# Score matmuls of a whole chunk in one visit, with four product tiles and an earlier exponential

**Profiler page.** How to read it: one execution, slowest core, us unless ns; L and a number is a source line. 1 busy time by engine, 2 the same in 40 slices (tenths; PEclk the granted TensorE clock), 3 DMA queues, 4 the chain that set the end, 5 groups by cost and what they waited for, 6 DMA issues and landing times.

```text
span 1163.6 us, 14431 instructions; the slowest of 8 cores (1161.8 to 1163.6 us)
## 1 busy us (share of the span) xinstructions
PE 1130.9 (97%) x5376; PEld 510.5 (44%) x5376; DVE 641.3 (55%) x597; ACT 268.3 (23%) x292; POOL 85.6 (7%) x170
## 2 busy tenths in 40 slices
PE   4899999999999999999999999999999999999997
PEld 2444444444444444444444444444444444444443
DVE  5623222267647674676466557656673656355565
ACT  4643333311122112211211121122112211121111
POOL 1010000000000000000000000000000000000000
PEclk9999999999999999999999999999999999999999
DMA  9464222243333333343333333343332225554613
GB/s 247 117 153 83 37 37 37 29 82 62 74 55 73 55 73 56 63 73 60 65 67 55 73 55 73 60 76 56 63 71 39 37 37 118 86 101 83 100 39 109
DMA packets 36436, 85.17 MB, mean 73 GB/s; under 512 B 5520, under 2 KB 5648, under 8 KB 36368
## 3 DMA queue, kind: packets, MB, share of 16 engines
q0 software_dynamic: 23040, 41.95, 25.5%
q1 hardware_dynamic: 13328, 42.29, 13.4%
HBM read 117.52 MB, written 8.65 MB: 108 GB/s over the span
## 4 chain that ended last, share of the span: by engine, by line
PE 95%; DMA 3%; DVE 1%; issue 1%; ACT 0%; POOL 0%; SPq 0%; DVEq 0%; ACTq 0%; POOLq 0%
PE slot L311 80%; PE slot L273 14%; DMA ring<-w 2%; PE aux L283 1%; DMA xt<-x 1%; PE aux L265 0%; POOL ring L578 0%; DVE xnT L443 0%; DVE smz L473 0%; DVE smr L475 0%; DVE abuf L527 0%; DVE Mx L494 0%; DVE mask L491 0%; ACT L417 0%; DVE abuf L531 0%
## 5 line engine op out<-in xcount | busy, mean ns | idle before, releaser
L311 PE MATMUL slot<-xnT,ring 128*128 128x512 bf16 x4096 | 885.5, 379 | 1.9 <-DVE Mx L494 1.2
L311 PEld LDWEIGHTS slot<-xnT,ring 128*128 128x128 bf16 x4096 | 400.5, 98 | 485.8 <-issue 3.5
L389 ACT ACTIVATE Cb<-slot,bt 128x1024 bf16<-128x1024 f32 x112 | 124.7, 1113 | 660.8 <-PE slot L311 660.8
L491 DVE SCALAR_TENSOR_TENSOR mask<-slot,bt,Mx 128x1024 uint16<-128x1024 f32 x112 | 143.6, 1282 | 166.2 <-PE slot L311 166.2
L504 DVE COPY_PREDICATED Fg<-mask,Cb 128x1024 bf16<-128x1024 uint16 x112 | 137.3, 1226 | 159.4 <-ACT Cb L389 159.4
L273 PE MATMUL slot<-xnT,ring 128*128 128x512 bf16 x768 | 174.6, 383 | 9.7 <-DVE xnT L443 8.1
L578 POOL DMA_DIRECT2D ring<-w x160 | 84.6, 530 | 1015.7 <-PE slot L311 814.8
L494 DVE SCALAR_TENSOR_TENSOR Mx<-slot,bt,Mx 128x1024 f32<-128x1024 f32 x112 | 143.7, 1283 | 12.8 <-DVE mask L491 1.4
L273 PEld LDWEIGHTS slot<-xnT,ring 128*128 128x128 bf16 x768 | 73.1, 99 | 100.8 <-issue 20.4
L452 DVE TENSOR_TENSOR prod<-qk 128x2048 bf16<-128x2048 bf16 x32 | 38.7, 1224 | 114.8 <-PE aux L283 110.0
L371 ACT ACTIVATE qk<-slot,bt 128x512 bf16<-128x512 f32 x64 | 43.9, 686 | 75.7 <-PE slot L273 75.7
(11 more groups left out here) (31 smaller groups left out, 119.8 us busy)
## 6 DMA issues: line engine op xcount, KB each, us to landing
ring<-w POOLq DMA_DIRECT2D x160, 256.0 KB, 4.4
abuf<-awgt SPq DMA_DIRECT2D x64, 256.0 KB, 4.6
xt<-x SPq DMA_DIRECT2D x16, 512.0 KB, 9.6
xre<-xf SPq DMA_DIRECT2D x16, 512.0 KB, 9.7
out<-abuf SPq DMA_DIRECT2D x16, 512.0 KB, 3.8
awgt<-Aw SPq DMA_DIRECT2D x8, 32.0 KB, 3.8
bt<-btab SPq DMA_DIRECT2D x1, 80.0 KB, 8.4
```

What stands on the lines that cost most here:

```text
L311: mm = e.matmul(ps[:, q * 512:(q + 1) * 512], weight(i)[:, k, :], rows[:, k, tok:tok + 512], start=(k == 0), stop=(k == KC - 1))
L389: e.activation(dst, slot("c", h)[:], AF.Identity, bias=bt[:, col:col + 1]).then_inc(c_out, 1)
L491: e.scalar_tensor_tensor(out=mask[:, n % 2, :], in0=ps[:], scalar=bt[:, col:col + 1], in1=Mx[:, half, :], op0=ALU.add, op1=ALU.is_gt).then ...
```

**Old kernel.**

- time, median of 3 runs: 1165.87 us (1165.68 to 1166.07)
- profiled execution: 1165.17 us, its span 1163.6 us
- PE busy: 1130.9 us (97% of the span)
- DVE busy: 641.3 us (55%)
- ACT busy: 268.3 us (23%)
- chain that ended last: PE 95%, DMA 3%, DVE 1%, issue 1%
- of the chain: main matmuls L311 / projections L273 / scores L283: 80% / 14% / 1%
- score matmuls L283: 128, first at 83.5 us, last at 222.5 us
- all waits of PE between 30 and 300 us: 14.3 us for ACT xnb and 8.1 us for DVE xnT (input stage), 1.5 us for a weight DMA, 1.2 us for DVE Mx, 0.7 us for ACT vA

**Reference program.**

```python
xn = layernorm(x)                      # x: (4, 4096, 1024), f32
# attention over the 4 sequences n, m (16 heads of 64), for every batch column
qkv = xn @ Wqkv.T + bqkv
scores = mask + scale * einsum('bnd,bmd->bnm', q, k)    # the mask adds nothing that the kernel has to compute for 4 sequences
s = (softmax(scores) @ v) @ Wproj.T + bproj
# eight components: for each output feature the one with the largest selector logit
logits = (xn @ sel_w.T + sel_b).reshape(b, s, o, 8)
comp = einsum('bsi,noi->bsno', xn, comp_w) + comp_b
g = silu(comp at argmax(logits))
out = x + s * g
```

**Patch.** There are four product tiles instead of two, no longer in memory shared with a later stage. TensorE takes the scores of a whole chunk, 16 matmuls, in one visit: chunk 0 after the second unit of chunk 2, every other chunk after the seventh unit of the next, and chunk 7 after the first selector half. The softmax scratch lies in the tile `abuf` that later receives the lane weights. The exponential stands before the eviction of the component half of h = 1 instead of after it.

```diff
-    smd = sb(es0, "smd", [128, 1024], F32)
-    smm = sb(es0, "smm", [128, 256], F32)
-    smz = sb(es0, "smz", [128, 256], F32)
-    smr = sb(es0, "smr", [128, 256], F32)
...
+    prod = sb(es0, "prod", [128, 4, 2048], BF16)
...
-    prod = sb(es_q, "prod", [128, 2, 2048], BF16)
...
+    abuf32 = abuf[:].rearrange("p a f -> p (a f)").bitcast(F32)
+    outs = abuf32.rearrange("p (a f) -> p a f", a=2)
+    smd, smm, smz, smr = abuf32[:, 0:1024], abuf32[:, 1024:1280], abuf32[:, 1280:1536], abuf32[:, 1536:1792]
...
         def score_matmuls(j):
             c, n = j // 4, j % 4
             e.wait_ge(prod_ok, j + 1)
-            pj = prod[:, j % 2, :].rearrange("p (m b) -> p m b", m=NSEQ)
+            pj = prod[:, j % 4, :].rearrange("p (m b) -> p m b", m=NSEQ)
...
+        def chunk_scores(c):
+            for n in range(NSEQ):
+                score_matmuls(4 * c + n)
...
                 for tb in range(4):
                     qkv_matmuls(c, comp, tb)
-                    at = comp * 4 + tb
-                    if c == 2 and at % 3 == 2:
-                        score_matmuls(2 * (at // 3))
-                        score_matmuls(2 * (at // 3) + 1)
-                    elif at % 3 == 2:
-                        score_matmuls((c - 1) * 4 + at // 3)
+                    if (c, comp, tb) == (2, 0, 1):
+                        chunk_scores(0)
+                    if (comp, tb) == (1, 2):
+                        chunk_scores(c - 1)
         e.wait_ge(qkv_out, NQKV)
         for h in range(NH):
             half_matmuls("s", h, xnT).then_inc(s_pe, 1)
             if h == 0:
-                score_matmuls(28)
-                score_matmuls(29)
+                chunk_scores(NC - 1)
             half_matmuls("c", h, xnT).then_inc(c_pe, 1)
-            if h == 0:
-                score_matmuls(30)
-                score_matmuls(31)
...
                 e.activation(Mx[:, half, :], slot("s", h)[:], AF.Identity,
                              bias=bt[:, col:col + 1]).then_inc(s0_out, 1)
+                if h == 1:
+                    e.wait_ge(dif_ok, 1)
+                    e.activation(smd, smd, AF.Exp, scale=SCALE).then_inc(exp_ok, 1)
...
             ffn_evict(h)
-            if h == 1:
-                e.wait_ge(dif_ok, 1)
-                e.activation(smd[:], smd[:], AF.Exp, scale=SCALE).then_inc(exp_ok, 1)
...
-            if j >= 2:
-                e.wait_ge(sc_pe, j - 1)
+            if j >= 4:
+                e.wait_ge(sc_pe, j - 3)
...
-            e.tensor_tensor(out=prod[:, j % 2, :].rearrange("p (m b) -> p m b", m=NSEQ),
+            e.tensor_tensor(out=prod[:, j % 4, :].rearrange("p (m b) -> p m b", m=NSEQ),
```

More of the change, by code:

```diff
@@ L148, in build_program @@
     es_g.close()
-    outs = abuf[:].rearrange("p a f -> p (a f)").bitcast(F32).rearrange("p (a f) -> p a f", a=2)
+    abuf32 = abuf[:].rearrange("p a f -> p (a f)").bitcast(F32)
+    outs = abuf32.rearrange("p (a f) -> p a f", a=2)
+    smd, smm, smz, smr = abuf32[:, 0:1024], abuf32[:, 1024:1280], abuf32[:, 1280:1536], abuf32[:, 1536:1792]
     psum = [es0.enter_context(nc.psum_tensor(f"slot{i}", [128, 1024], F32)) for i in range(3)]
@@ L456, in by_m @@
         def by_m(tile):
-            return tile[:].rearrange("p (a m b) -> p a m b", a=2, m=NSEQ)
+            return tile.rearrange("p (a m b) -> p a m b", a=2, m=NSEQ)
         def by_b(tile):
-            return tile[:].rearrange("p (a m b) -> p a b m", a=2, m=NSEQ)
+            return tile.rearrange("p (a m b) -> p a b m", a=2, m=NSEQ)
         def over_m(tile):
-            return tile[:].rearrange("p (a b) -> p a b", a=2).unsqueeze(2).broadcast_to((128, 2, NSEQ, 128))
+            return tile.rearrange("p (a b) -> p a b", a=2).unsqueeze(2).broadcast_to((128, 2, NSEQ, 128))
         def softmax_head():
             e.wait_ge(sc_pe, 32)
-            e.tensor_reduce(out=smm[:], in_=by_b(aux), axis=AX.X, op=ALU.max).then_inc(sm_step, 1)
+            e.tensor_reduce(out=smm, in_=by_b(aux[:]), axis=AX.X, op=ALU.max).then_inc(sm_step, 1)
             e.wait_ge(sm_step, 1)
-            e.tensor_tensor(out=by_m(smd), in0=by_m(aux), in1=over_m(smm), op=ALU.subtract).then_inc(dif_ok, 1)
+            e.tensor_tensor(out=by_m(smd), in0=by_m(aux[:]), in1=over_m(smm), op=ALU.subtract).then_inc(dif_ok, 1)
         def softmax_tail():
             e.wait_ge(exp_ok, 1)
-            e.tensor_reduce(out=smz[:], in_=by_b(smd), axis=AX.X, op=ALU.add).then_inc(sm_step, 1)
+            e.tensor_reduce(out=smz, in_=by_b(smd), axis=AX.X, op=ALU.add).then_inc(sm_step, 1)
             e.wait_ge(sm_step, 2)
-            e.reciprocal(smr[:], smz[:]).then_inc(sm_step, 1)
+            e.reciprocal(smr, smz).then_inc(sm_step, 1)
             e.wait_ge(sm_step, 3)
-            e.tensor_tensor(out=by_m(Aw), in0=by_m(smd), in1=over_m(smr), op=ALU.mult).then_inc(a_ok, 1)
+            e.tensor_tensor(out=by_m(Aw[:]), in0=by_m(smd), in1=over_m(smr), op=ALU.mult).then_inc(a_ok, 1)
         def compare(h):
```

**Outcome.** Run time stayed within half a per cent, down by 0.41%.

The changed kernel takes 1160.68 us (median of 6 runs, 1160.48 to 1161.23); the kernel before, beside it, took 1165.65 us. The ratio is 0.9959, with an interval from 0.9948 to 0.9969: 4.97 us are gone. The forecast was 3.2 us, in a range that ended at 1161.9 us.

The account below looks back on a forecast made before the run. TensorE was taken to bound the stretch almost without a gap. Fewer score visits (2.0 us) plus the vanished wait for the maximum (1.2 us) made 3.2 us saved: 1162.7 us, between 1161.9 and 1164.1.

Parts of the forecast that it names:

- A visit was taken to cost 0.11 us: Score matmuls among the projections: a visit itself costs TensorE 0.11 us whatever its length; 18 fewer visits save 2.0 us.
- The count of visits on the chain: Score visits: 26 become eight of sixteen, so 18 go, all on TensorE's chain, at 0.11 us each.
- The wait for the softmax: TensorE's wait for the comparison's maximum: exponential about 3.5 us earlier, so the whole 1.17 us goes.
- The fear that sixteen matmuls would wait for the fourth product: Each of eight visits waits 1.23 us for the fourth product: 6.6 us slower, 1172.5 us; slower given 0.04.

**Why the prediction had the right cause and too small a size.**

**A visit was taken to cost 0.11 us; it costs 0.22.** This is the step that failed. The forecast compared a visit of eight score matmuls (0.55 us in the chain) with one of four (0.33 us) and called what is left, 0.11 us, the price of a visit. That is only the way in. The way back is paid in the first projection matmul behind the visit, so it stood in the line of the projections: 24 took 5.29 us, while the chain after has 96 in 20.83 us and 40 in 8.74, which is 0.216 us a matmul and 5.18 us for 24. With one 128x128 matmul in place of the four 128x32 ones of each product, at the same 26 places (it leaves out most of the sums, so the scores are other numbers), the pieces fell to 0.22 and 5.18 us and the kernel to 5.57 us under the kernel before: 0.22 us for each of the 25 visits on the chain (the 26th lies in another wait). So the visits, forecast at 2.0 us, were worth 3.5 us.

**The main cause of the gain is the fewer changes of TensorE's tile shape.** The changed kernel is 4.97 us faster. With its 26 old visits put back and all else left changed, it is only 1.43 us faster: the grouping carries 3.54 us of the 4.97. The intervals on these times are about 1.2 us, but the traces say it without that noise: from the first projection of chunk 2 to TensorE's last weight load, where the eight cores agree within 0.02 us, the old visits cost 3.53 us. By the pieces it should be 17 visits x 0.22 = 3.7 us, less the 0.2 us below.

**The count of visits on the chain was one too high.** The forecast had all 18 visits on the chain. The one behind the last projection lay in TensorE's wait for the last eviction, which was 0.70 us long with the visit and is 1.03 us long without it; grouping it saved nothing and moved its four score matmuls (0.22 us) out of the wait onto the chain.

**The wait for the softmax was right, and a little under-priced.** The forecast took the whole wait of 1.17 us for the comparison's maximum as gone if the exponential came ahead of one eviction. After, that wait isn't there. With the exponential alone put back behind the eviction, the trace has it again with 1.17 us, and the kernel gains 3.51 us instead of 4.97, that is 1.46 us less; the kernel with the exponential early and the old visits gains 1.43 us. From the first projection of chunk 2 to the last weight load it is 1.33 us both times. The profile counts the wait from the end of a matmul, 0.38 us after its start, while the next one is due after 0.216 us, so a wait of 1.17 us costs 1.17 + 0.38 - 0.22 = 1.33 us.

**The fear that sixteen matmuls would wait for the fourth product did not come true.** No wait of TensorE for a product stands in the trace after.

**The parts add up.** From the first projection of chunk 2 to the last weight load the changed kernel is 4.86 us shorter than the kernel before: 3.53 us for the grouping and 1.33 us for the exponential. So the four tiles and the moved scratch bring nothing measurable by themselves; the tiles are what lets a visit take sixteen. Sized from the pieces, 17 x 0.22 - 0.22 + 1.33 = 4.85 us. The other 0.1 us of the measured 4.97 lies within the interval.

**What to carry to other kernels.**

Price an interruption by the whole period from one to the next, against the rate of the undisturbed stream, not by the length of the interruption's own line; half of its cost can stand in the line of the work that it interrupts. Where small-tile matmuls stand between full-tile ones, collect as many as the buffers allow in each visit, or use a full tile if it costs no more matmul time. Here it would cost more: four matmuls of 128x32 side by side take the 2048 columns of a product in 0.215 us, and 128x128 matmuls of 512 columns, at 0.216 us each, would take four times that (an estimate from these two rates; no run tried it). An operation that another engine waits for goes ahead of an eviction that isn't ready yet and that nobody waits for, if its own operand is ready. Price a wait of TensorE from start to start of its matmuls, too.

**What the runs showed of the hardware.**

Going from 128x128 to 128x32 tiles on TensorE and back costs about 0.11 us each way, whatever the number of matmuls in the visit. Around such a change the weight loads don't run ahead as usual. The timeline of the weight loads of the kernel before, round one visit:

```profile
106.81 0.10 PEld L283 LDWEIGHTS aux<-prod,Zr 128*32 128x32 bf16 x4 [0.42 <-issue]
107.14 0.55 PEld L273 LDWEIGHTS slot<-xnT,ring 128*128 128x128 bf16 x4 [0.23 <-issue]
```

The load stands still for 0.42 us ahead of the visit, where a matmul's period of 0.216 us less a load of 0.10 us makes the usual gap 0.12 us. In the kernel with 128x128 score matmuls these loads run in one row with the projections':

```profile
106.04 1.39 PEld L273 LDWEIGHTS slot<-xnT,ring 128*128 128x128 bf16 x7
```

The Trainium skill, page TensorEngine Tiling (Array Packing), section Tiling Modes, says: "Changing tiling mode (not just tile) drains the TensorE". The runs fit that, with 0.22 us for the change there and back. Whether the 0.11 us is the emptying of the array itself or the weight load of 0.10 us that is no longer hidden was not tried apart.

Within a visit, four score matmuls of 128x32 on four column tiles take 0.215 us together, the time of one 128x128 matmul (0.22 us in the chain of the kernel with full tiles).
